# A fused decoder layer on 8 cores: the last chunk of FFN weights is rounded on GpSimd, with new orders of work and loads

**Trace summary.** How to read it: one execution, slowest core, us unless ns; L and a number is a source line. 1 busy time by engine, 2 the same in 40 slices (tenths; PEclk the granted TensorE clock), 3 DMA queues, 4 the chain that set the end, 5 groups by cost and what they waited for, 6 DMA issues and landing times.

```text
span 88.3 us, 1734 instructions; the slowest of 8 cores (87.0 to 88.3 us)
## 1 busy us (share of the span) xinstructions
PE 81.1 (92%) x591; PEld 58.9 (67%) x591; DVE 65.4 (74%) x157; ACT 54.9 (62%) x124; POOL 31.0 (35%) x27
## 2 busy tenths in 40 slices
PE   5999689999999899999999999999999999789930
PEld 5997658846544334865577889987999557749520
DVE  0000377799995798998899979679969979999741
ACT  0600568379484827897797599853859532858720
POOL 2000008000009604448229901990889017017000
PEclk9999999999999999999999999999999999999999
DMA  0879899999999999998300000000000000000001
GB/s 0 250 185 255 242 347 295 264 251 321 315 349 295 316 343 355 325 352 293 135 13 0 0 0 0 7 0 0 0 0 0 0 7 0 0 0 0 7 0 30
DMA packets 3895, 12.26 MB, mean 139 GB/s; under 512 B 688, under 2 KB 1328, under 8 KB 3632
## 3 DMA queue, kind: packets, MB, share of 16 engines
q1 hardware_dynamic: 3456, 11.83, 43.8%
q10 hardware_dynamic: 432, 0.33, 1.1%
HBM read 12.09 MB, written 0.07 MB: 138 GB/s over the span
## 4 chain that ended last, share of the span: by engine, by line
PE 49%; DMA 25%; DVE 11%; SPq 9%; issue 2%; ACT 1%
DMA wq<-in_wq 25%; PE ps L872 12%; PE ps L852 12%; SPq L268 6%; PE ps L796 4%; PE ps L813 4%; PE ps L804 4%; PE ps L900 3%; SPq L278 2%; PE ps L706 1%; PE ps L958 1%; PE ps L880 1%; DVE small L492 1%; PE ps L966 1%; PE ps L835 1%
## 5 line engine op out<-in xcount | busy, mean ns | idle before, releaser
L319 POOL TENSOR_TENSOR ffn<-ffn,mx_blocks 128x1024 f32<-128x1024 f32 x6 | 11.4, 1911 | 15.4 <-DVE mx_blocks L635 15.4
L326 POOL TENSOR_TENSOR mx_s<-mx_q,mx_blocks 128x1024 bf16<-128x1024 bf16 x6 | 11.6, 1930 | 12.0 <-DVE mx_q L652 11.7
L430 ACT ACTIVATE probs<-ps,small 128x256 f32<-128x256 f32 x24 | 12.9, 565 | 2.9 <-PE ps L852 2.0
L872 PEld LDWEIGHTS ps<-values,probs 128*128 128x128 f32 x96 | 12.6, 191 | 1.2 <-ACT probs L430 0.6
L872 PE MATMUL ps<-values,probs 128*128 128x129 f32 x96 | 13.3, 276 | 0.0
L715 PE MATMUL ps<-warm 128*128 128x128 bf16 x146 | 11.0, 249 | 1.1 <-DVE warm L467 1.1
L715 PEld LDWEIGHTS ps<-warm 128*128 128x128 bf16 x146 | 10.5, 115 | 1.9 <-DVE warm L467 1.1
L640 DVE SCALAR_TENSOR_TENSOR ffn<-ps,ffn 128x512 f32<-128x512 f32 x12 | 8.2, 682 | 3.0 <-ACT ps L459 2.9
L459 ACT ACTIVATE ps<-ffn 128x512 f32<-128x512 bf16 x12 | 7.3, 606 | 3.0 <-DVE mx_q L648 3.0
L648 DVE SCALAR_TENSOR_TENSOR mx_q<-ps,ffn 128x512 bf16<-128x512 f32 x12 | 8.2, 685 | 0.7 <-POOL mx_s L326 0.5
L852 PE MATMUL ps<-wk_ctx,k_ctx_t 128*128 128x256 f32 x32 | 8.6, 382 | 0.0
(11 more groups left out here) (153 smaller groups left out, 158.1 us busy)
## 6 DMA issues: line engine op xcount, KB each, us to landing
ffn<-in_ffn SPq DMA_DIRECT2D x6, 512.0 KB, 19.5
wq<-in_wq SPq DMA_DIRECT2D x1, 2048.0 KB, 21.9
wo<-in_wo SPq DMA_DIRECT2D x1, 2048.0 KB, 28.8
ctx_t<-in_ctx_t SPq DMA_DIRECT2D x1, 512.0 KB, 8.8
wk_ctx<-in_wk_ctx SPq DMA_DIRECT2D x1, 512.0 KB, 10.1
wv_ctx<-in_wv_ctx SPq DMA_DIRECT2D x1, 512.0 KB, 12.2
wk<-in_wk SPq DMA_DIRECT2D x1, 512.0 KB, 22.9
wv<-in_wv SPq DMA_DIRECT2D x1, 512.0 KB, 26.9
```

The lines of the kernel that those rows point to most:

```text
L319: pool.tensor_tensor(by_block(ffn[:, i]), by_block(ffn[:, i]), per_block(mx_blocks[:, 1, i]), ALU.mult)\
L326: pool.tensor_tensor(by_block(mx_s[:, i % 2]), by_block(mx_q[:, i % 2]), per_block(mx_blocks[:, 2, i]), ALU.mult)\
L430: act.activation(probs[:, i], ps[:, SBANKS[i % 3], 0:GW], ACT.Exp, bias=other_bias if kt == KT - 1 else shift, scale=k_rms[:, kt * NKV + g ...
L872: last = pe.matmul(ps[:, o_bank(g, r), r * VW:(r + 1) * VW], probs[:, i, r * P:(r + 1) * P], values[:, kt, g], start=(i % KT == 0 and r == ...
```

**Starting point.**

- Time, median of 3 runs: 90.25 us (90.22 to 92.76)
- The profiled execution's own time: 90.68 us
- Span, slowest core (all cores): 88.3 us (87.0 to 88.3)
- PE, DVE, ACT, POOL busy: 92%, 74%, 62%, 35%
- Granted TensorE clock: 0.986 to 1.0 on every core
- VectorE mx_add, mx_round, 128x512: x12, mean 682 and 685 ns
- GpSimd mx_unit, mx_back, 128x1024: x6, mean 1911 and 1930 ns
- wq, issue to landing: 21.9 us, 2048 KB

**Reference program.**

```python
# x: (2, 256, 256); context: (2, 512, 256)
x = layernorm(x + spectral_attention(x))        # FFT per head, cumulative sum, inverse FFT, W_o
x = layernorm(x + cross_attention(x, context))  # 16 heads of 128, 4 KV heads, RMS norm and RoPE on q and k,
                                                # keys = context (512) and causal self (256), softmax, wo
x = layernorm(x + ffn(x))

def ffn(x):
    gate, up = mx_linear(x, w_gate), mx_linear(x, w_up)      # (1024, 256) each
    return mx_linear(silu(gate) * up, w_down)                # (256, 1024)

def mx_linear(x, w):       # both sides rounded in blocks of 32 that share a power-of-two scale
    return einsum("bsh,oh->bso", quantize_mx(x, 2, 3, 2, 7.5), quantize_mx(w, 2, 1, 2, 6.0))

def quantize_elem(x, ebits, mfrac, max_norm):
    priv = maximum(floor(log2(abs(x))), 2 - 2 ** (ebits - 1))
    scale = exp2(priv - mfrac)
    return clip(round(x / scale) * scale, -max_norm, max_norm)
```

**Patch.** Chunks 0 to 4 are rounded as before. For chunk 5, ScalarE writes the magnitudes of the whole chunk to SBUF in bf16 (pool_abs), VectorE floors them in place (mx_floor), and GpSimd does the two rounding passes over 1024 columns (pool_add, pool_round). The lists of all four engines are written anew, and so is the order of the loads.

```diff
+BY_DVE = 5
 PE_ORDER = [
-    ... ("residual_in", 1), ("cumsum", 0), ("k_ctx", 0), ("k_ctx", 1), ("spec_turn", 0), ("k_ctx", 2), ("attn_out", 0), ("v_ctx", 0),
-    ("spec_turn", 1), ("k_ctx", 3), ("v_ctx", 1), ("attn_out", 1), ("k_sums", 0), ("x1_turn", 0), ("v_ctx", 2), ("x1_turn", 1), ("q_project", 0),
-    ("q_project", 1), ("k_select", 0), ("k_seq", 0), ("k_seq", 1), ("v_ctx", 3), ("q_turn", 0), ...
+    ... ("residual_in", 1), ("cumsum", 0), ("k_ctx", 0), ("k_ctx", 1), ("spec_turn", 0), ("k_ctx", 2),
+    ("attn_out", 0), ("k_ctx", 3), ("spec_turn", 1), ("v_ctx", 0), ("attn_out", 1), ("v_ctx", 1), ("v_ctx", 2), ("x1_turn", 0), ("x1_turn", 1),
+    ("v_ctx", 3), ("q_project", 0), ("k_sums", 0), ("q_project", 1), ("k_select", 0), ("k_seq", 0), ...
 ACT_ORDER = [
-    ("mx_abs", 8), ("exp", 18), ("o_turn", 1), ("exp", 19), ("exp", 20), ("mx_abs", 9), ("exp", 21), ("exp", 22), ("exp", 23), ("root_table", 1),
-    ("o_turn", 2), ("o_turn", 3), ("o_turn", 4), ("mx_abs", 10), ("ln_root", 2), ("mx_abs", 11), ("silu_table", 0), ...
+    ("exp", 18), ("exp", 19), ("mx_abs", 8), ("exp", 20), ("exp", 21), ("exp", 22), ("pool_abs", 5), ("o_turn", 1), ("mx_abs", 9), ("exp", 23),
+    ("o_turn", 2), ("o_turn", 3), ("root_table", 2), ("o_turn", 4), ("ln_root", 2), ("silu_table", 0), ...
 DVE_ORDER = [
-    ("mx_round", 8), ("mx_add", 9), ("mx_round", 9), ("mx_turn", 2), ("drain", 3), ("drain", 4), ("mx_turn", 3), ("halves", 0), ("mx_clip", 4),
-    ("mx_add", 10), ("mx_round", 10), ("mid_norm", 0), ("centre", 0), ("quant_x", 0), ("mx_add", 11), ("mx_round", 11), ("mx_clip", 5), ("gate", 0),
+    ("mx_round", 8), ("mx_turn", 2), ("mx_floor", 5), ("mx_add", 9), ("drain", 3), ("drain", 4), ("mx_round", 9), ("halves", 0), ("mx_clip", 4),
+    ("mx_turn", 3), ("mid_norm", 0), ("centre", 0), ("quant_x", 0), ("mx_clip", 5), ("gate", 0), ("fin", 0),
 POOL_ORDER = [
-    ... ("mx_unit", 4), ("mx_back", 2), ("mx_back", 3), ("mx_unit", 5), ("mx_back", 4), ("mx_back", 5),
+    ... ("mx_unit", 4), ("mx_back", 2), ("mx_unit", 5), ("mx_back", 3), ("pool_add", 5), ("mx_back", 4),
+    ("pool_round", 5), ("mx_back", 5),
 LOADS = [
-    "idft", "rope_q", "ident", "ctx_t", "w_ot", "wk_ctx", "cum", "mask", "wv_ctx", "ffn1", "ffn0", "ffn2", "wq", "ffn3", "wk", "ffn4", "rope_k", "wv", "fold", "wo", "ffn5",
+    "rope_q", "ident", "idft", "w_ot", "ctx_t", "wk_ctx", "cum", "wv_ctx", "ffn1", "ffn0", "ffn2", "wq", "ffn3", "wk", "fold", "wv", "ffn4", "mask", "rope_k", "ffn5", "wo",

+        mx_mag = sb("mx_mag", (CHUNKS - BY_DVE) * CW, BF16)[:].rearrange("p (i n) -> p i n", n=CW)
...
+                elif what == "pool_add":
+                    pool.wait_ge(S["mx_floored"], i - BY_DVE + 1)
+                    pool.tensor_tensor(ffn[:, i], mx_mag[:, i - BY_DVE], ffn[:, i], ALU.subtract)\
+                        .then_inc(S["pool_added"], 1)
+                elif what == "pool_round":
+                    pool.wait_ge(S["pool_added"], i - BY_DVE + 1)
+                    pool.wait_ge(S["mx_back_done"], i - 1)
+                    pool.tensor_tensor(mx_q[:, i % 2], mx_mag[:, i - BY_DVE], ffn[:, i], ALU.subtract).then_inc(S["pool_rounded"], 1)
...
+                elif what == "pool_abs":
+                    act.wait_ge(S["mx_unit_done"], i + 1)
+                    cut = ffn[:, i].bitcast(BF16).rearrange("p (n h) -> p n h", h=2)[:, :, 1]
+                    act.activation(mx_mag[:, i - BY_DVE], cut, ACT.Abs, scale=ROUND).then_inc(S["pool_abs_done"], 1)
...
+                elif what == "mx_floor":
+                    dve.wait_ge(S["pool_abs_done"], i - BY_DVE + 1)
+                    dve.tensor_scalar(mx_mag[:, i - BY_DVE], mx_mag[:, i - BY_DVE], 1.5 * ROUND, None, ALU.max).then_inc(S["mx_floored"], 1)
                 elif what == "mx_clip":
-                    dve.wait_ge(S["mx_rounded"], 2 * i + 2)
+                    dve.wait_ge(*((S["mx_rounded"], 2 * i + 2) if i < BY_DVE else (S["pool_rounded"], i - BY_DVE + 1)))
```

More of the change, by code:

```diff
@@ L52 @@
 PE_ORDER = [
-    ("warm", 0), ("warm", 2), ("features", 0), ("project", 0), ("project", 1), ("features", 1), ("combine_out", 0), ("project", 2), ("project", 3),
-    ("residual_in", 0), ("residual_in", 1), ("cumsum", 0), ("k_ctx", 0), ("k_ctx", 1), ("spec_turn", 0), ("k_ctx", 2), ("attn_out", 0), ("v_ctx", 0),
-    ("spec_turn", 1), ("k_ctx", 3), ("v_ctx", 1), ("attn_out", 1), ("k_sums", 0), ("x1_turn", 0), ("v_ctx", 2), ("x1_turn", 1), ("q_project", 0),
-    ("q_project", 1), ("k_select", 0), ("k_seq", 0), ("k_seq", 1), ("v_ctx", 3), ("q_turn", 0), ("k_sums", 1), ("v_seq", 0), ("k_select", 1),
@@ L57 @@
[L57 to L64, removed]
@@ L65 @@
-    ("warm", 1), ("down_turn", 0), ("xq", 0), ("gate", 0), ("warm", 3), ("down_turn", 1), ("residual", 0), ("iq", 0), ("iq", 1), ("iq", 2),
-    ("down", 0), ("iq", 3), ("down", 1), ("down", 2), ("down", 3),
+    ("warm", 0), ("warm", 2), ("features", 0), ("project", 0), ("project", 1), ("features", 1), ("combine_out", 0), ("project", 2),
+    ("residual_in", 0), ("project", 3), ("residual_in", 1), ("cumsum", 0), ("k_ctx", 0), ("k_ctx", 1), ("spec_turn", 0), ("k_ctx", 2),
+    ("attn_out", 0), ("k_ctx", 3), ("spec_turn", 1), ("v_ctx", 0), ("attn_out", 1), ("v_ctx", 1), ("v_ctx", 2), ("x1_turn", 0), ("x1_turn", 1),
@@ new lines @@
+    ("v_ctx", 3), ("q_project", 0), ("k_sums", 0), ("q_project", 1), ("k_select", 0), ("k_seq", 0), ("k_seq", 1), ("v_seq", 0), ("k_sums", 1),
+    ("q_turn", 0), ("k_select", 1), ("v_seq", 1), ("scores", 0), ("q_turn", 1), ("scores", 1), ("products", 0), ("scores", 2), ("scores", 3),
+    ("products", 1), ("scores", 4), ("scores", 5), ("scores", 6), ("products", 2), ("scores", 7), ("scores", 8), ("scores", 9), ("products", 3),
+    ("scores", 10), ("products", 4), ("products", 5), ("scores", 11), ("products", 6), ("products", 7), ("products", 8), ("scores", 12),
@@ new lines @@
+    ("scores", 13), ("scores", 14), ("products", 9), ("products", 10), ("scores", 15), ("products", 11), ("products", 12), ("products", 13),
+    ("scores", 16), ("scores", 17), ("scores", 18), ("products", 14), ("o_turn", 0), ("products", 15), ("scores", 19), ("products", 16),
+    ("scores", 20), ("products", 17), ("products", 18), ("scores", 21), ("scores", 22), ("products", 19), ("scores", 23), ("products", 20),
+    ("products", 21), ("o_turn", 1), ("products_b", 18), ("products_b", 19), ("products_b", 20), ("products", 22), ("heads", 0), ("products_b", 21),
@@ L67 @@
+    ("products_b", 22), ("products", 23), ("o_turn", 2), ("products_b", 23), ("heads", 1), ("o_turn", 3), ("heads", 2), ("o_turn", 4), ("heads", 3),
+    ("fold", 0), ("heads", 4), ("warm", 1), ("down_turn", 0), ("xq", 0), ("gate", 0), ("warm", 3), ("down_turn", 1), ("residual", 0), ("iq", 0),
+    ("iq", 1), ("iq", 2), ("down", 0), ("iq", 3), ("down", 1), ("down", 2), ("down", 3),
 ]
 ACT_ORDER = [
-    ("features", 0), ("square", 0), ("square", 1), ("high", 0), ("root", 0), ("features", 1), ("root", 1), ("m_out", 0), ("square", 2), ("high", 1),
@@ L70 @@
[L70 to L73, removed]
@@ L74 @@
-    ("exp", 3), ("exp", 4), ("exp", 5), ("exp", 6), ("exp", 7), ("exp", 8), ("q_turn", 1), ("exp", 9), ("mx_abs", 5), ("exp", 10), ("exp", 11),
-    ("exp_table", 0), ("exp", 12), ("o_turn", 0), ("exp", 13), ("mx_abs", 6), ("exp", 14), ("exp", 15), ("mx_abs", 7), ("exp", 16), ("exp", 17),
-    ("mx_abs", 8), ("exp", 18), ("o_turn", 1), ("exp", 19), ("exp", 20), ("mx_abs", 9), ("exp", 21), ("exp", 22), ("exp", 23), ("root_table", 1),
-    ("o_turn", 2), ("o_turn", 3), ("o_turn", 4), ("mx_abs", 10), ("ln_root", 2), ("mx_abs", 11), ("silu_table", 0), ("xq", 1), ("silu", 0),
@@ L78 @@
-    ("down_turn", 0), ("root_table", 2), ("down_turn", 1), ("iq", 0), ("iq", 1), ("iq", 2), ("iq", 3), ("ln_root", 3),
+    ("features", 0), ("square", 0), ("square", 1), ("root", 0), ("root", 1), ("features", 1), ("high", 0), ("square", 2), ("m_out", 0), ("root", 2),
+    ("high", 1), ("square", 3), ("high", 2), ("k_ctx", 0), ("root", 3), ("spec_turn", 0), ("k_ctx", 1), ("k_ctx", 2), ("spec_turn", 1), ("k_ctx", 3),
+    ("v_ctx", 0), ("ln_root", 0), ("ln_root", 1), ("v_ctx", 1), ("x1_turn", 0), ("mx_abs", 0), ("v_ctx", 2), ("q_sq", 0), ("q_root", 0),
@@ new lines @@
+    ("k_sums", 0), ("x1_turn", 1), ("mx_abs", 1), ("v_ctx", 3), ("q_sq", 1), ("k_root", 0), ("k_seq", 0), ("mx_abs", 2), ("q_root", 1), ("k_seq", 1),
+    ("mx_abs", 3), ("k_sums", 1), ("v_seq", 0), ("q_turn", 0), ("k_root", 1), ("exp", 0), ("v_seq", 1), ("exp", 1), ("exp", 2), ("exp_table", 0),
+    ("exp", 3), ("exp", 4), ("exp", 5), ("exp", 6), ("mx_abs", 4), ("exp", 7), ("exp", 8), ("exp", 9), ("q_turn", 1), ("exp", 10), ("mx_abs", 5),
+    ("exp", 11), ("exp", 12), ("exp", 13), ("mx_abs", 6), ("exp", 14), ("exp", 15), ("mx_abs", 7), ("exp", 16), ("exp", 17), ("o_turn", 0),
@@ L79 @@
+    ("exp", 18), ("exp", 19), ("mx_abs", 8), ("exp", 20), ("exp", 21), ("exp", 22), ("pool_abs", 5), ("o_turn", 1), ("mx_abs", 9), ("exp", 23),
```

(28 more changed lines are left out.)

**Forecast.** TensorE was taken to bound the kernel where the change acts. Order -0.35 us and norm -0.15 us sum to -0.5 us, 90.25 to 89.75 us; predicted 89.7 us, range 88.9 to 90.8 us.

**Effect.** Run time went up by 1.9%.

The change made the kernel slower: 92.44 us (median of 4 runs, 92.05 to 92.58) against 90.47 us before (4 runs), a ratio of 1.0192, 95% interval 1.0151 to 1.0232. The medians lie about 2.0 us apart, and the time is outside the predicted range. In a few executions one or more cores were late and the time was more than 1.5% above the fastest of its kernel; the ratios leave these executions out (the medians given do not), and rows shown from such an execution are of a core that was not late.

A forecast was written before the change was run, and what follows sets the result against it.

The forecast's parts named there:

- That TensorE is the bound up to 73.7 us, and VectorE counts only behind it: Query projection to last output-projection matmul: TensorE rows follow without a wait; VectorE's FFN work counts only from 73.7 us on.
- That the new order gives 0.3 to 0.4 us: Ahead of the query projection: fourth v_ctx and loads moved, filling TensorE's 0.42 us gap, wq landing 0.2 us sooner; -0.35 us.
- That taking two VectorE passes from ahead of the norm is worth at most 0.15 us: Ahead of the second layer norm: output projection ends only at 73.72 us, statistics began at 73.89, so about 0.15 us.
- That GpSimd's rounding is free, because it ends near 76.5 us and its result is wanted near 77.2 us: Chunk 5 rounding on GpSimd: 3.8 us more work, ending near 76.5 us, before the clip wants it near 77.2 us.
- That the kernel keeps its clock: TensorE's clock through the kernel: taken for granted, with no term or size in the prediction.
- The strongest way to the other side: ScalarE stalls on GpSimd's late 1.91 us unit pass of chunk 5, ahead of two output copies and last exponential; about 91.2 us.

**Why the prediction was wrong.**

**The main cause.** GpSimd's second rounding pass of chunk 5 ran beside the second layer norm and held up VectorE, and TensorE, idle for longer, lost its clock on some cores. A multiply of 128x4 numbers on the chain took 1.28 us in place of 0.23, until the GpSimd pass ended. TensorE's wait for the quantised x grew from 0.49 to 1.44 us. Behind it TensorE ran at half clock for a while on two of the eight cores of the profiled run, and the 40 warm-up matmuls ahead of the down projection (matmuls whose result nobody reads, there to keep TensorE busy) took 4.03 us in place of 2.41 on the slowest. By the mean clocks 1 to 3 cores were hit in each of the four runs, and the slowest core was always one of these. With that one pass run five microseconds earlier (from 69.26 in place of 74.27 us), ahead of GpSimd's write-back of chunk 4, the kernel took 89.95 us; with the pass left in place and 18 more warm-up matmuls in the gap it took 90.95 us; as changed it takes 92.44. So the stall is worth about 1.0 us and the clock about 1.5 us, and the rest of the change gains about 0.7 us (a ratio of 0.9925 to the kernel before). The gain agrees with the traces of the slowest cores: the norm starts 0.32 us earlier, and another stall of 0.38 us, described below, is gone.

**That TensorE is the bound up to 73.7 us, and VectorE counts only behind it:** held. The output projection ended at 73.52 us in place of 73.72.

**That the new order gives 0.3 to 0.4 us:** it gave 0.2 us on the slowest core. The wait of 0.42 us ahead of the query projection was filled as forecast, but a wait of 0.41 us opened ahead of the first context keys at 17.9 us, where TensorE now waits for VectorE's low part of the key weights. ScalarE's new list puts the high part of these weights further back and it starts at 15.48 us in place of 14.86, so the low part starts at 16.55 us in place of 15.94.

**That taking two VectorE passes from ahead of the norm is worth at most 0.15 us:** held. The statistics now start 0.05 us behind the end of the output projection, where it was 0.17 us before, a gain of 0.12 us.

**That GpSimd's rounding is free, because it ends near 76.5 us and its result is wanted near 77.2 us: this is the step that failed.** The time itself came out, partly by luck: the pass ended at 76.42 us, as it took 0.24 us longer than assumed (2.15 us, where 1.91 was taken from the multiply of the same shape) and began 0.24 us earlier. What the prediction asked was when the result is wanted. It did not ask what VectorE does meanwhile, and put the cost of the pass to VectorE at nothing; it was 1.05 us. The trace of the kernel before already had the answer behind the gate:

```profile
79.14 1.91 POOL L326 TENSOR_TENSOR mx_s<-mx_q,mx_blocks 128x1024 bf16<-128x1024 bf16 x1 [4.63 <-DVE mx_q L652]
...
80.54 0.55 DVE L501 TENSOR_SCALAR small<-small 128x16 uint32<-128x16 uint32 x1
81.12 0.17 DVE L502 TENSOR_SCALAR small<-small 128x16 int32<-128x16 int32 x1
```

The 128x16 VectorE operation at 80.54 us took 0.55 us, where its neighbours took 0.17, and it ended at 81.09 us, just as GpSimd's write-back of chunk 5 did (79.14 + 1.91 = 81.05). It is no single case: on core 0 of the kernel before, all four rows in which a VectorE tensor_scalar from SBUF to SBUF starts inside a GpSimd pass end behind that pass, by 0.04 to 0.29 us. One of them is the clip of a chunk, also a tensor_scalar, at 46.58 us, 0.88 us long where the clip at 72.09 us took 0.43. The change took the stall at 80.54 us away, since that write-back now starts at 78.43 us, and put one nearly three times as long in its place: + 1.05 - 0.38 = + 0.67 us. Less the 0.32 us by which the norm starts earlier this leaves about 0.35 us on a core that keeps its clock; the fallen clock adds 4.03 - 2.41 = 1.62 us. Together that is the 2.0 us by which the span of core 0 grew (88.3 to 90.3 us).

The Trainium skill has a rule on its page "SBUF — State Buffer", section "Who interferes with whom": a tensor_scalar whose operands meet the conditions of a two-port mode can take the port pair that VectorE shares with GpSimd, whoever comes first holds it for the whole instruction, and a tensor_reduce never contends. By that rule the trace agrees: the 128x4 tensor_scalar, begun 0.89 us behind the start of the pass, ended within 0.02 us of its end, and the tensor_reduce inside the same pass took its usual 0.29 us.

**That the kernel keeps its clock:** the prediction took this for granted and had no term for it; this is the second step that failed, and it cost about 1.5 us. In the kernel before, with a TensorE wait of 0.49 us there, no core's clock falls behind the gate. With 18 warm-up matmuls fewer the kernel before idles 1.50 us at that place, its VectorE multiply keeps its 0.23 us, and it takes 92.09 us in place of 90.61: the gap alone costs about 1.5 us (1.0 to 2.8 by the interval of that comparison), though there more cores were hit than after the change. The other way round, filling the gap with 18 more of them took the kernel after from 92.44 to 90.95 us. The page "TensorE: Matmul & The Clock Gate" of the Trainium skill, section "What's actually happening", says that the clock has the two levels 2.4 and 1.2 GHz; by that rule the trace agrees, with a granted clock on core 0 of 1.00 up to 79.5 us and 0.50 from 80.7 to 82.7 us.

**The strongest way to the other side** was named as ScalarE waiting for GpSimd's unit pass of chunk 5. That pass ended at 61.75 + 1.91 = 63.66 us and held up nothing. The side came out as feared, but through another engine, and the time was 1.2 us above the 91.2 us given for that case.

**What to carry to other kernels.**

Before work is moved to GpSimd, list what VectorE does on the chain during each new GpSimd pass, not only when the result is wanted: a two-microsecond pass can cost VectorE nearly its whole length through one tiny tensor_scalar. Look in the old trace for a small VectorE operation that takes longer than its twins and ends with a GpSimd pass; then place long passes where VectorE is off the chain. Where warm-up matmuls bridge a wait, their number is fitted to that wait, and whatever lengthens the wait has to lengthen the bridge.

**What the runs showed of the hardware that was not expected.**

A TensorE wait of 1.44 or 1.50 us, where 0.49 was harmless, was enough for the clock to fall, and only on some cores. In the traces of the last three kernels of the table every core that fell there has a mean granted clock of 0.980 or less, and every other core 0.987 or more. For the executions without a trace the table goes by that mean:

| Kernel | TensorE wait, us | cores with a mean clock of 0.981 or less, in each run | time, us |
|---|---|---|---|
| before | 0.49 | none in 19 runs | 90.61 |
| after, pass moved earlier | 0.39 | none in 8 runs, 1 in 2 runs | 89.95 |
| after, 62 warm-up matmuls | 0.43 | none in 9 runs, 1 in 1 run | 90.95 |
| after | 1.44 | 2, 2, 3, 1 | 92.44 |
| before, one more GpSimd pass | 1.44 | 2, 2, 1, 3 | 93.08 |
| before, 26 warm-up matmuls | 1.50 | 2, 7, 6, 4, 2, 6 | 92.09 |

In each of the 14 runs of the last three kernels the slowest core is one of those hit. So a fall that struck one core in four (8 of 32 after the change) was paid in every run. What decides which cores fall stays open.

The mean alone does not say where a clock fell. Of the three single cores in the rows with 0.39 and 0.43 us, one was profiled, with a mean of 0.981. Its 40 warm-up matmuls behind the gate took the usual 2.41 us; its clock was 0.50 to 0.55 from 11 to 14 us, near the start of the kernel, behind a TensorE wait of 1.87 us where the other seven cores waited 0.73 to 1.47 us and kept theirs. Where the clock of the other two (0.980 and 0.974) fell is not known.

The two losses also add up, as far as the sizes are known: 90.61 us, with about 1.5 us for the clock (the gap alone) and 1.0 us for the stall, makes 93.1 us, and the kernel before with one more GpSimd pass, which has both, took 93.08.
